# Linear attention as (queries × keys) × context instead of queries × (keys × context), with moved key columns, residual and late weight load

### Which function is being tuned?

```python
def layer0(Q, KV):                       # softmax cross attention, then feed-forward
    q, k, v = heads(layer_norm(Q) @ Wq + bq), heads(KV @ Wk + bk), heads(KV @ Wv + bv)
    x = Q + softmax(q @ k.T / 4) @ v @ Wo + bo
    return x + silu(layer_norm(x) @ W1 + b1) @ W2 + b2

def layer1(query, key, value, gamma, beta):   # key = value = ctx
    Q_phi, K_phi = elu(query), elu(key)
    KV = einsum('bnd,bne->bde', K_phi, value)
    Z = 1.0 / (einsum('bnd,bd->bn', Q_phi, K_phi.sum(axis=1)) + 1e-6)
    x = query + einsum('bnd,bde->bne', Q_phi, KV) * Z[..., None]
    return layer_norm(x) * gamma + beta
```

### What does the change do?

The product is reassociated. `mixing` multiplies phi of the keys with phi of the queries into a scores bank (120 × 256), ScalarE and VectorE split it into `mix_hi` and `mix_lo`, and `linear_attention` multiplies that with the context. `linear_state` and its splits are gone. Phi of the keys is now taken from the transposed context in bank 0 of X, for batch f, and kept in four buffers until batch d. ScalarE scales the result into `x3` and GpSimd adds the residual `x2`, in place of one VectorE operation. In TensorE's order `k_columns` moves ahead of the first up block, `linear_attention` behind it, the second half of the second up block ahead of the second half of the scores, and `max_columns` ahead of the first down block. In the first period the load of W2 and of three rows is issued behind the copies of the keys.

```diff
@@ sync
-            load_weight(w2_in, W2, w2_loaded)
-            for dst, v in ((b2_all, b2), (gamma_all, gamma), (beta_all, beta)):
-                sp.dma_start(dst[:], ...to_broadcast([P, D])).then_inc(rows_loaded, 16)
...
                     copy_keys()
+                    if is_first(f):
+                        load_weight(w2_in, W2, w2_loaded)
+                        for dst, v in ((b2_all, b2), (gamma_all, gamma), (beta_all, beta)):
+                            sp.dma_start(dst[:], ...to_broadcast([P, D])).then_inc(rows_loaded, 16)
@@ tensor
-            def linear_attention(e, b, tiles=range(QT)):
-                pe.wait_ge(qpT_split, done(e) + (tiles[0] if is_last(e) else 0))
-                pe.wait_ge(kv_split, done(e, KD))
+            def mixing(e, b):
+                pe.wait_ge(qpT_split, done(e) + (QT - 1 if is_last(e) else 0))
+                pe.wait_ge(kp_split, done(e))
                 if b is not None:
                     pe.wait_ge(probs_set, done(b, PAIRS))
                 else:
-                    pe.wait_ge(x3_set, number(e))
-                for t in tiles:
-                    split_mm(S[:, 2 + t, 0:KVW], lambda c, s: (qpT_hi, qpT_lo)[s][:, c, t * P:(t + 1) * P],
-                             lambda c, m: (kv_hi, kv_lo)[m][:, e.slot, c], KD).then_inc(la_ps, 1)
+                    wait(pe, mixed, number(e))
+                split_mm(S[0:LK, 2, 0:LQ], lambda c, s: (kp_hi, kp_lo)[s][:, c],
+                         lambda c, m: (qpT_hi, qpT_lo)[m][:, c], KD).then_inc(mix_ps, 1)
+
+            def linear_attention(e):
+                pe.wait_ge(mix_split, done(e))
+                pe.wait_ge(c_split, done(e))
+                for t in range(QT):
+                    split_mm(S[:, 3 - t, 0:KVW], lambda _, s: (mix_hi, mix_lo)[s][:, t * P:(t + 1) * P],
+                             lambda _, m: (c_hi, c_lo)[m][:, odd(e)], 1).then_inc(la_ps, 1)
...
@@ scores
                 if t == 0 and half == 1 and e is not None:
-                    pe.wait_ge(x3_set, done(e))
+                    pe.wait_ge(mixed, done(e))
...
-            def linear_state(b, d, f):
-                ...
-                for c in range(KD):
-                    split_mm(X[:, 2 + c, 0:KVW], lambda _, s: (kp_hi, kp_lo)[s][:, c * P:(c + 1) * P],
-                             lambda _, m: (c_hi, c_lo)[m][:, b.slot], 1).then_inc(kv_ps, 1)
@@ tensor, period
                 if e is not None:
-                    linear_attention(e, b)
-                up(0)
-                if b is not None:
-                    attention_columns(b, f, d, e)
+                    mixing(e, b)
                 if f is not None:
                     k_columns(f, a, e)
+                up(0)
+                if e is not None:
+                    linear_attention(e)
+                if b is not None:
+                    attention_columns(b, f, d, e)
                 up(1, [0])
                 if a is not None:
                     scores(a, b, e, 0, 0)
+                up(1, [1])
+                if a is not None:
                     scores(a, b, e, 0, 1)
-                up(1, [1])
...
                 up(3)
+                if a is not None:
+                    max_columns(a)
                 down(0)
-                if a is not None:
-                    max_columns(a)
...
                 down(1)
-                if b is not None:
-                    linear_state(b, d, f)
@@ scalar, period
+                    act.wait_ge(cT_split, done(f))
+                    nc.scalar.activation(k_phi[:, f.slot], X[:, 0, 0:KD * LK]..., ACT.Relu, scale=-1.0).then_inc(c_mined, 1)
+                    act.wait_ge(c_mined, done(f))
+                    nc.scalar.activation(k_phi[:, f.slot], k_phi[:, f.slot], ACT.Exp, scale=-1.0).then_inc(c_exped, 1)
                     act.wait_ge(kv_rows_ps, done(f))
                     nc.scalar.copy(k_rows[:], X[0:LK, 3, 0:D]).then_inc(k_copied, 1)
+                if e is not None:
+                    act.wait_ge(mix_ps, done(e))
+                    nc.scalar.copy(mix_hi[:], S[0:LK, 2, 0:LQ]).then_inc(mix_hid, 1)
...
+                    for t in range(QT):
+                        last = nc.scalar.activation(x3[:, t], S[:, 3 - t, 0:D], ACT.Identity, scale=z_inv[:, t:t + 1])
+                    last.then_inc(mixed, 1)
...
-                    for c in range(KD):
-                        act.wait_ge(kv_ps, done(b, KD, c + 1))
-                        nc.scalar.copy(kv_hi[:, b.slot, c], X[:, 2 + c, 0:KVW]).then_inc(kv_hid, 1)
@@ vector
-                for t in range(QT):
-                    last = V.scalar_tensor_tensor(out=x3[:, t], in0=S[:, 2 + t, 0:D], scalar=z_inv[:, t:t + 1],
-                                                  in1=x2[:, t], op0=ALU.mult, op1=ALU.add)
-                last.then_inc(x3_set, 1)
...
+                    dve.wait_ge(mix_hid, done(e))
+                    lo_part(mix_lo[:], S[0:LK, 2, 0:LQ], mix_hi[:]).then_inc(mix_split, 1)
...
-                    for c in range(KD):
-                        lo_part(kv_lo[:, b.slot, c], X[:, 2 + c, 0:KVW], kv_hi[:, b.slot, c]).then_inc(kv_split, 1)
@@ gpsimd, period
+                if e is not None:
+                    pool.wait_ge(mixed, done(e))
+                    pool.wait_ge(x2_set, done(e))
+                    for t in range(QT):
+                        last = G.tensor_tensor(x3[:, t], x3[:, t], x2[:, t], ALU.add)
+                    last.then_inc(x3_set, 1)
```

More of the change, by code:

```diff
@@ L11, with odd, turn @@
 AX = mybir.AxisListType
-Batch = namedtuple("Batch", "half slot")
+Batch = namedtuple("Batch", "four slot")
 def number(b):
-    return 2 * b.half + b.slot
+    return 4 * b.four + b.slot
+def odd(b):
+    return b.slot % 2
+def turn(b):
+    return 2 * b.four + b.slot // 2 + 1
 def done(b, per=1, k=None):
@@ L50, in build @@
     SCALE = float(DH) ** -0.5
-    assert QT == 2 and KD == 2 and B % 2 == 0 and B >= 10 and QT * D == BANK and SCALE == 0.25
+    assert QT == 2 and KD == 2 and B % 4 == 0 and B >= 16 and QT * D == BANK and SCALE == 0.25
     es = ExitStack()
@@ L192, in line @@
             def line(n):
[L193 removed]
+                return [Batch(m // 4, m % 4) if 0 <= m < B else None for m in (n + 1, n, n - 1, n - 2, n - 3, n - 4)]
             for n in range(-1, B + 4):
@@ L210, in is_first @@
         def is_first(b):
-            return isinstance(b.half, int) and b == Batch(0, 0)
+            return isinstance(b.four, int) and b == Batch(0, 0)
         def is_last(b):
-            return b is not None and isinstance(b.half, int) and number(b) == B - 1
+            return b is not None and isinstance(b.four, int) and number(b) == B - 1
         def k_bank(f):
@@ L225, in load_x @@
                     wait(sp, sem_, number(b) - 1)
-                sp.dma_start(xs[:, b.slot], x[bass.ds(number(b), 1)].rearrange("b (t p) d -> p (b t) d", p=P)
-                             ).then_inc(x_loaded[b.slot], 16)
+                sp.dma_start(xs[:, odd(b)], x[bass.ds(number(b), 1)].rearrange("b (t p) d -> p (b t) d", p=P)
+                             ).then_inc(x_loaded[odd(b)], 16)
             def load_c(b):
-                for sem_ in (cT_ps, k_phi_set, c_split):
-                    wait(sp, sem_, number(b) - 1)
+                for sem_ in (cT_ps, c_split):
+                    wait(sp, sem_, number(b) - 3)
                 sp.dma_start(cs[:, b.slot], ctx[bass.ds(number(b), 1)].rearrange("b k d -> k (b d)")
@@ L296, in copy_keys @@
                                          ).then_inc(k_stacked, 16)
-                new = g is not None and not (isinstance(g.half, int) and g.half == 0)
+                new = g is not None and not (isinstance(g.four, int) and number(g) < 2)
                 if new:
@@ L373, in context_columns @@
             def context_columns(f, a, d, e):
-                pe.wait_ge(c_loaded[f.slot], 16 * (f.half + 1))
+                pe.wait_ge(c_loaded[f.slot], 16 * (f.four + 1))
                 if e is not None:
@@ L432, in ffn_up @@
                     else:
-                        pe.wait_ge(kv_split, done(d, KD))
+                        wait(pe, act_set, NU * number(d))
                 if u == 1 and i == 0 and f is not None:
@@ L596, in period @@
                         last_q_phi_columns(e, t)
-                    for t in range(QT):
-                        linear_attention(e, b, [t])
+                    mixing(e, b)
+                    linear_attention(e)
                     return
@@ L612, in period @@
                 if e is not None:
-                    linear_attention(e, b)
+                    mixing(e, b)
+                if f is not None:
+                    k_columns(f, a, e)
                 up(0)
+                if e is not None:
+                    linear_attention(e)
                 if b is not None:
                     attention_columns(b, f, d, e)
-                if f is not None:
-                    k_columns(f, a, e)
                 up(1, [0])
@@ L638, in period @@
                 up(3)
```

(83 more changed lines are left out.)

139 lines of the change are left out of this document (68 added, 71 removed).

### What did one profiled run look like?

One profiled execution on the slowest core, in us unless ns is written; L12 is line 12 of the kernel. 1 busy time (PEld: TensorE's weight loads), 2 busy tenths in 40 slices (PEclk: granted clock), 3 DMA queues, 4 the chain that ended last, 5 costly groups with the idle time before them and its releaser, 6 DMA issues.

```text
span 926.0 us, 21786 instructions
## 1 busy us (share of the span) xinstructions
PE 892.5 (96%) x7640; PEld 818.4 (88%) x7640; DVE 671.4 (73%) x1543; ACT 578.1 (62%) x1259; POOL 560.6 (61%) x911
## 2 busy tenths in 40 slices
PE   6879999999999999999999999999999999999996
PEld 3558999999999999999999999999999999998885
DVE  4666777777777777777777777777777777777755
ACT  3546667666666766666676666666666666666542
POOL 5234356765665676565567656566765656676556
PEclk9789999999999999999999999999999999999998
DMA  7333344442344444234444423444442244443000
GB/s 212 62 61 58 57 81 80 76 63 59 59 68 81 81 76 64 59 57 69 80 81 76 66 59 56 69 80 82 75 67 60 55 69 80 81 76 52 15 13 34
DMA packets 56675, 63.69 MB, mean 69 GB/s; under 512 B 8051, under 2 KB 44021, under 8 KB 56566
## 3 DMA queue, kind: packets, MB, share of 16 engines
q1 hardware_dynamic: 56134, 61.51, 37.8%
q10 hardware_dynamic: 432, 0.79, 0.6%
HBM read 15.87 MB, written 8.39 MB: 26 GB/s over the span
## 4 chain that ended last, share of the span: by engine, by line
PE 91%; DVE 4%; DMA 2%; ACT 1%; issue 1%; SPq 1%; POOL 1%; POOLq 0%; DVEq 0%; ACTq 0%
PE X L536 19%; PE X L442 18%; PE X L328 17%; PE S L552 6%; PE S L458 6%; PE X L568 6%; PE X L366 5%; PE S L328 5%; PE S L404 3%; PE S L366 2%; PE X L382 1%; DMA k_stack<-k_hi 1%; PE S L491 1%; PE X L478 1%; DVE neg_max L944 1%
## 5 line engine op out<-in xcount | busy, mean ns | idle before, releaser
L1247 POOL TENSOR_TENSOR a_lo<-act_f,a_hi 128x512 fp32r<-128x512 f32 x128 | 163.8, 1292 | 177.5 <-ACT a_hi L699 177.5
L835 ACT ACTIVATE probs_all<-S 120x512 f32<-120x512 f32 x256 | 135.2, 602 | 30.6 <-PE S L552 30.6
L442 PE MATMUL X<-hT_lo,w_hi 128*128 128x256 f32 x512 | 148.2, 290 | 0.0
L705 ACT ACTIVATE late<-X 128x512 f32<-128x512 f32 x128 | 75.8, 592 | 112.7 <-PE X L442 112.7
L536 PE MATMUL X<-w_lo,a_hi 128*128 128x256 f32 x512 | 145.3, 284 | 0.0
L442 PE MATMUL X<-hT_hi,w_lo 128*128 128x256 f32 x512 | 143.0, 279 | 0.0
L442 PE MATMUL X<-hT_hi,w_hi 128*128 128x256 f32 x512 | 142.8, 279 | 0.0
L536 PE MATMUL X<-w_hi,a_hi 128*128 128x256 f32 x512 | 142.4, 278 | 0.0
L536 PE MATMUL X<-w_hi,a_lo 128*128 128x256 f32 x512 | 142.4, 278 | 0.0
L944 DVE TENSOR_REDUCE neg_max<-S 128x8 f32<-128x960 f32 x128 | 141.0, 1144 | 0.2 <-PE S L458 0.2
L952 DVE SCALAR_TENSOR_TENSOR act_f<-late,X 128x512 f32<-128x512 f32 x128 | 86.9, 679 | 36.4 <-ACT late L705 36.2
(11 more groups left out here) (169 smaller groups left out, 2415.1 us busy)
## 6 DMA issues: line engine op xcount, KB each, us to landing
q_stack<-q_hi SPq DMA_DIRECT2D x62, 256.0 KB, 5.6
xs<-in_x_dram SPq DMA_DIRECT2D x32, 256.0 KB, 2.7
q_stack<-q_lo SPq DMA_DIRECT2D x31, 256.0 KB, 7.0
out_dram<-x_tiles SPq DMA_DIRECT2D x31, 256.0 KB, 2.1
k_stack<-k_hi SPq DMA_DIRECT2D x128, 60.0 KB, 4.2
cs<-in_ctx_dram SPq DMA_DIRECT2D x32, 120.0 KB, 2.1
k_stack<-k_lo SPq DMA_DIRECT2D x64, 60.0 KB, 4.0
act_f<-in_L_xattn_W_dram SPq DMA_DIRECT2D x1, 1024.0 KB, 7.7
```

The lines of the kernel that those rows point to most:

```text
L442: last = nc.tensor.matmul(o, (w1_hi, w1_lo)[s][:, c, m * P:(m + 1) * P], (hT_hi, hT_lo)[v][:, c], start=(n == 0), stop=(n == len(parts) - 1))
L705: nc.scalar.activation(th[:, u % 2], X[:, 2 + u % 2], ACT.Tanh, scale=0.5).then_inc(th_set, 1)
L835: nc.scalar.activation(probs[:, 2 * p:2 * p + 2], S[0:LK, p % 4].rearrange("k (h q) -> k h q", h=2), ACT.Exp).then_inc(probs_set, 1)
L1247: G.tensor_tensor(a_lo[:, u], act_f[:, u], a_hi[:, u].bitcast(F32), ALU.subtract).then_inc(a_split, 1)
```

### How long did it take before?

| | before |
|---|---|
| median of 3 runs | 928.46 us |
| the profiled execution's own time | 927.86 us |
| its span in the profile | 926.0 us |
| busy: TensorE matmul (PE) | 892.5 us, 96% |
| busy: TensorE weight load (PEld) | 818.4 us, 88% |
| busy: VectorE (DVE) | 671.4 us, 73% |
| busy: ScalarE (ACT) | 578.1 us, 62% |
| busy: GpSimd (POOL) | 560.6 us, 61% |
| mean granted TensorE clock | 0.984 |

### Faster or slower?

Run time went up by 1.2%.

The changed kernel took 938.75 us (median of 4 runs, 938.36 to 939.65) against 928.19 us for the kernel before beside it: a ratio of 1.012 with a 95% interval of 1.0108 to 1.0133, so 1.2% slower. The forecast was 908 us, 900 to 917.

The account below looks back on a forecast made before the run. It took TensorE's own work alone to set the time mid-span, as long as no new wait opens: 928.5 - 22.7 (matmuls) + 4 (waits) - 3 (start) + 1.5 (tail) = 908 us, range 900 to 917.

Parts of the forecast that it names:

- The matmuls saved: TensorE, every batch: twelve matmuls removed, twelve added at about 1.43 us, leaving 0.71 us less per batch, 22.7 us over 32.
- The waits: Middle, row maxima's transposes now ahead of a down block: VectorE can be late, 0.1 to 0.2 us a period, 4 us in all.
- The start: First period: copies of the keys took 8.59 us behind the load of W2; moving that load gains about 3 us.
- The tail: Last tiles: mixing and two splits now stand in line before each tile's product, about 1.5 us more.
- The move of the residual to GpSimd: Residual addition: the move takes work from VectorE; no size of its own in the sum.
- The rival named: Second half of scores waits for ScalarE's late scaling, maxima behind it: over 0.9 us lost per period, about 932 us; slower 0.05.

### Why was the prediction wrong?

**Main cause.** The change made the kernel 1.2% slower because its gain in the steady state almost vanished into two waits of TensorE, while its reorderings cost the start 6.8 us and the tail 8.4 us. By the two spans: 6.8 - 4.0 + 8.4 = 11.2 us. Of the 31 us between forecast (908 us) and result, the waits account for about 11, the start for about 10 and the tail for about 7; the rest is not placed, since start and tail are read with their share of the saved matmuls in them. With half a down block moved into each of the two waits, the start's loads and order as before, and the last feed-forward period reordered on ScalarE and GpSimd, the same reassociated kernel took 913.82 us, 0.984 of the kernel before.

**The matmuls saved: right.** The forecast counted six matmuls or 0.71 us less a batch. With the two waits filled the period is about 26.28 us against 26.98, so 0.70 us.

**The waits: the step that failed in the middle.** The forecast put 0.1 to 0.2 us of waiting on each period, 4 us in all, at the transposes of the row maxima. Two waits with 0.53 us together were measured, about 15 us in all. The one at the transposes took 0.30 us, since VectorE's run of work up to the maxima ended later than TensorE came, as the forecast feared but sized too small. In the kernel before, the maxima were there 1.1 us after TensorE had begun the 1.4 us down block that the change puts behind the transposes (518.23 against 517.13 us). So the forecast counted on VectorE to come about 1 us earlier, without a sum for it; it came about 0.8 us earlier. That taking the low part of the keys sooner helps was right: with it put back late, the wait grew to 0.80 us. A second wait, of 0.23 us in every period, was not in the forecast at all: the linear state had stood between the hidden columns and the transposed scores, where ScalarE's and VectorE's split of those columns takes longer than the down block beside it. Before, the split ended 0.46 us ahead of TensorE; with 0.71 us of matmuls taken out there, TensorE would come 0.25 us too early, and 0.23 us was measured. That these agree so well is in part luck: TensorE starts only 0.15 us after the split's end, and from the transposes of the hidden columns to that end it now takes 1.95 us, where it took 2.14. So the work that was removed had been cover for a wait, and a third of its worth was gone for that alone. With TensorE's other work moved there, and at the maxima, both waits were gone and the kernel went from 938.75 to 924.93 us. With the second place alone filled it went to 934.19 us; the first alone was not tried.

**What the chain names is not always what costs.** The chain of waits of the kernel after runs through the copies of the keys and the high part that waits for them. Yet with half a down block moved into each of the two waits the middle period fell to 26.28 us, with that wait left as it was. When that high part and its low part were moved later, so that nothing waited early, the kernel did not gain but lost, 953.07 us, because 0.58 us of VectorE's work left an idle stretch and entered the run ahead of the maxima. The copies cost only where they land late: in single periods, up to 0.9 us longer, with the high part behind them starting half a microsecond to one later than usual.

**The start: wrong sign.** The forecast read 8.59 us for the first copies of the keys as time behind the load of W2, and gave 3 us for moving that load. The copies landed no earlier: at 20.60 + 8.59 = 29.2 us before, and the next high part, which waits for them, starts at 29.27 us after. With the load put back ahead of them they landed at 28.55 us, so they had not stood behind it. The load of W2 itself now landed at 31.6 us, ScalarE waited for it, and batch 1's normalisation stood behind its high parts and ended at 36.4 instead of 28.6 us. The change moves that normalisation behind the high parts in ScalarE's order; the shortened diff ahead does not show this line, and the forecast did not follow it. VectorE's low part of W2 had moved too, beside GpSimd's addition `x_bo`, which took 5.58 us instead of 3.58; so the next load of queries was issued 5.2 us later, 3.2 of them from ScalarE's delay. The start cost 6.8 us, where 3 us of gain were forecast; with loads, normalisation and W2's low part in their old places batch 4 began 7.7 us earlier and the kernel took 934.5 us.

**The tail: one term sized too small, and another missing.** The forecast had 1.5 us for mixing and two splits in line; they cost 2.3 us, 3.64 us from the queries' low part to the divisor against 1.34 before, with the mixing at the lower clock. This is read from traces, and no kernel isolated it. The larger part was put at nothing. The move of the residual to GpSimd was counted as relief for VectorE only, and neither it nor the scaling on ScalarE was placed in these engines' orders for the last period. In the last feed-forward period the scaling stands ahead of all high parts of the hidden blocks and the residual ahead of the low parts, and the down blocks need both. That stopped TensorE for 4.7 us (909.1 to 913.82), and the down blocks behind it, at a granted clock of 0.70 to 0.74 at first, took 7.29 us instead of 5.82. With only that period reordered, on both engines, TensorE did not stop and the kernel took 933.67 us; its tail still lost 2.5 us.

**The rival named** was that each period loses over 0.9 us at the second half of the scores. It did not happen: the period got shorter, by 0.17 us, and the loss is in the start and the tail. That this rival's 932 us lies nearer to the result than the forecast is luck.

### What carries over to other kernels?

Before work is taken out of the engine that sets the pace, look at what the other engines finish beside exactly that work: by as much as the time removed exceeds the slack there, a wait opens (0.25 us by that sum here, 0.23 measured), and other work of the same engine has to be moved in. Sum the steady state, the start and the tail apart, and follow every engine's new order through the first and last periods, where one instruction moved ahead of another is not hidden by a neighbour batch. And read the waits of a full engine from the spacing of its starts, since gaps of a few tenths of a microsecond do not show in its idle time.

### What did the runs show of the hardware?

GpSimd's two additions for `x_bo` take 1.43 us in the middle of the span. In the first period they took 3.58 us before, beside 2.34 us of VectorE's low part of W1, and 5.58 us after, when the low part of W2 had been moved there too (timelines of GpSimd and VectorE, after):

```profile
41.37 5.58 POOL L1296 TENSOR_TENSOR x_bo<-xs,bo_all 128x256 f32<-128x256 f32 x2 [16.40 <-DVE bo_all L936]
```

```profile
41.22 2.34 DVE L932 TENSOR_TENSOR w_lo<-act_f,w_hi 128x1024 fp32r<-128x1024 f32 x2
...
44.08 2.27 DVE L918 SCALAR_TENSOR_TENSOR w_lo<-late,w_hi 128x2048 fp32r<-128x2048 f32 x1
```

With W2's low part back in its old place they took 3.47 us. The additions grow by about the length of the VectorE instructions beside them, which do not grow here: W2's low part took 2.26 us before, where GpSimd had only an instruction of 0.2 us beside it, which took 2.03 us there. Elsewhere it is VectorE that grows. The low part of phi of the keys takes 0.39 us in the middle, with GpSimd idle, and 1.33 us in the tail, where it comes while GpSimd's run of low parts (912.40 to 917.60) is under way:

```profile
913.89 1.33 DVE L951 TENSOR_TENSOR kp_lo<-k_phi,kp_hi 128x240 fp32r<-128x240 f32 x1
```

The Trainium skill, page "SBUF — State Buffer", section "SBUF: two separate sides", says that a VectorE instruction with two SBUF inputs and a GpSimd instruction that reads SBUF exclude each other for a whole instruction; these rows agree, in both directions.

A stop of TensorE cost more than its length here: the down blocks behind it took 7.29 us, against 5.94 us in the kernel in which only the last feed-forward period was reordered and TensorE did not stop. The stretches around the last down blocks of the kernel after (columns as above; the last three are the clock, the DMA share and GB/s):

```profile
909.00:912.00 3.00, 0.12 (x1) 0.00 (x0) 0.99 (x4) 1.91 (x6) 0.96 (x2) 1.00 0.13 43
912.00:915.00 3.00, 1.18 (x5) 1.21 (x6) 2.52 (x6) 1.02 (x2) 3.00 (x4) 0.74 0.00 0
915.00:918.00 3.00, 3.00 (x21) 3.00 (x20) 0.22 (x1) 0.00 (x0) 2.83 (x4) 0.70 0.02 5
918.00:921.00 3.00, 3.00 (x27) 2.88 (x25) 0.00 (x0) 0.00 (x0) 2.43 (x6) 1.00 0.00 0
```

The matmuls that restart after 4.7 us of standstill run at a mean clock of 0.70 from 915 to 918 us, part of the time at the lower of the two levels, and at 1.00 only then: 21 matmuls in the same 3 us in which 27 run later. In the last chain (926 to 928 us) the clock is 0.50, the lower level of 1.2 GHz, and the six matmuls of the mixing take 1.65 us against 0.71 us for six at the full clock.
